# Group sums by TensorE in column tiles, and a forward transform built from its non-negative rows, in a Fourier-layer kernel on one Trainium2 core

## The chip, the cores and the metric

The kernel runs on one core of a Trainium2 chip. The metric is the device time of one execution in microseconds (us), lower is better. The engines are TensorE (PE; its weight loads are shown apart as PEld), VectorE (DVE), ScalarE (ACT), GpSimd (POOL) and SyncE (SP, which only issues DMAs here). All numbers are float32.

## What is computed

Two layers, each `x + conv(groupnorm(x))`, on an image stack x of 8 batches, 32 channels and 128 x 128 pixels. Only the first half of the first layer concerns the change:

```python
def _gn(v, G=32, eps=1e-5):              # v: (8, 32, 128, 128)
    g = v.reshape(B_, H_, W_, G, C_ // G)
    m = jnp.mean(g, axis=(1, 2, 4), keepdims=True)
    s = jnp.var(g, axis=(1, 2, 4), keepdims=True)
    return ((g - m) / jnp.sqrt(s + eps)).reshape(v.shape)

x_ft = symmetric_padding(rfftshift(jnp.fft.rfft2(x, norm='forward')), im_shape, im_shape)
out_ft = jnp.einsum('bixy,ioxy->boxy', x_ft, multiplier)
out = jnp.fft.irfft2(irfftshift(out_ft), s=im_shape, norm='forward')

x = x + _L0_conv_ref(_gn(x), L0_conv_weight_real, L0_conv_weight_imag)
```

The groups of the normalization are four neighbouring image columns, taken over all 32 channels and all 128 rows of a batch. The second layer (an attention over spectra) follows in later stages, which the change does not touch.

## The kernel before

The kernel is a row of stages. Each has its own tiles and semaphores, every engine has its own program (`@block.sync`, `@block.scalar` and so on), and a barrier stands between two stages. Within a stage each engine runs a hardware loop over channels, two channels a round (`u` is 0 or 1, and picks one of two buffers); a wait written `prev2(s, i, u)` is for what happened to the same buffer a round ago. Nothing is sorted by a scheduler: the order on an engine, that of DMAs among them, is the order of the code.

**Stage 0, group statistics (lines 284 to 362).** x is read as 128 partitions of long contiguous runs, in 16 loads of 1 MB (L307). ACT squares each load (L319). DVE adds the load to `s0_sum` (L332) and the squares to `s0_sumsq` (L335), 128x2048 each. When all is added, PE brings the partitions together: 32 matmuls with 128x128 weights and 8 moving columns (L358), then one with the group matrix (L362), and DVE and ACT make the scale and the shift of each group out of it (L338 to L347).

**Stage 1, forward transform (lines 367 to 490).** For each of 32 channels SP loads the images of 8 batches as `s1_x` 128x1024 (L385), in runs of 512 bytes. PE transforms along image rows: 8 matmuls with a 128x128 image as weights and the 256 columns of `g1` (cosines, then sines, of all 128 row frequencies) moving (L401). ACT and DVE copy the product out of PSUM, scaled by the group's factor (L439, L471), and DVE adds the shift (L479). PE then transforms along columns: 16 matmuls of 130 moving columns, one for the real and one for the imaginary part of each batch (L416, L417). ACT and DVE copy the spectrum out of PSUM (L429), and ACT issues two stores of 260 KB to `xs_d` (L454). PE runs one channel ahead with its rows: in a turn it makes the rows of channel c+1, then the columns of channel c. ACT and DVE follow in the same order.

**Stage 2** multiplies the spectra by the mixing weights (L573), which stream in from memory. **Stage 3** transforms back, adds x, which is loaded again by channel (L665), and sums up the next group statistics. The second layer's stages come after line 797.

Of the kernel before, what the change touches and what calls it, by code (L numbers as in the profile page):

```python
# [7 lines left out]
ALU = mybir.AluOpType  # L8
# [23 lines left out]
ROW_C = np.array([c for g in range(4) for c in range(2) for k in range(KQ)])  # L32

# [12 lines left out]
def shape_constants():  # L46
# [25 lines left out]
    for r in range(P):  # L72
# [18 lines left out]
    hf = (np.arange(N) + 64) % N  # L91
    t0 = 2 * np.pi * np.outer(y, hf) / N
    g1 = np.concatenate([np.cos(t0), -np.sin(t0)], 1) / N
# [9 lines left out]
        ("g1", g1), ("g2a", np.concatenate([ar, ai], 1)), ("g2b", np.concatenate([-ai, ar], 1)),  # L103
# [57 lines left out]
def lay_mixer(w_re, w_im):  # L161

    w = np.stack([np.asarray(w_re), np.asarray(w_im)], 0).reshape(2, T, T, 16, 2, 4, 5, 13)
    return np.ascontiguousarray(w.transpose(3, 6, 4, 0, 1, 7, 5, 2)).reshape(16, 5, P, 13 * 4 * T)
# [35 lines left out]
def build(nc, x, w_all, consts, cat, weights, wat, out):  # L200
# [49 lines left out]
    with whole:  # L250
# [33 lines left out]
        with ExitStack() as st:  # L284
            def sb(name, cols):
                return st.enter_context(nc.sbuf_tensor(name, [P, cols], F32))
            SW = 2 * CW
            STEPS = 2 * PIX // SW
            xin = [sb(f"s0_x{u}", SW) for u in range(2)]
            sq = [sb(f"s0_q{u}", SW) for u in range(2)]  # L290
            acc, acq = sb("s0_sum", SW), sb("s0_sumsq", SW)
            x_flat = x.rearrange("b (q t) y w -> (b q) (t y w)", t=2)
            cols, grp, tmp = sb("s0_cols", 16), sb("s0_grp", 16), sb("s0_tmp", 8)
            const_in, zeroed, col_ps = sem("const_in"), sem("s0_zeroed"), sem("s0_col_ps")
            x_in = sem("s0_x_in", 2)
            squared, summed, sqsummed = (sem("s0_" + n, 2, 1) for n in ("squared", "summed", "sqsummed"))
            lk, col_sb, grp_ps, var_ready, root_ready = (
                sem("s0_" + n) for n in ("link", "col_sb", "grp_ps", "var_ready", "root_ready"))
            with nc.Block() as block:
                @block.sync  # L300
                def _(sp):
                    sp.dma_start(cst[:, :], consts).then_inc(const_in, 16)
                    with sp.Fori(0, STEPS // 2) as i:
                        for u in range(2):
                            sp.wait_ge(*prev2(summed, i, u))
                            sp.wait_ge(*prev2(squared, i, u))
                            sp.dma_start(xin[u][:, :], x_flat[:, bass.ds((2 * i + u) * SW, SW)]).then_inc(x_in[u], 16)  # L307

# [4 lines left out]
                @block.scalar  # L313
                def _(act):
                    with act.Fori(0, STEPS // 2) as i:
                        for u in range(2):
                            act.wait_ge(*now(x_in, i, u, 16))
                            act.wait_ge(*prev2(sqsummed, i, u))
                            nc.scalar.activation(sq[u][:, :], xin[u][:, :], ACT.Square).then_inc(squared[u], 1)  # L319
                    act.wait_ge(var_ready, 1)  # L320
                    nc.scalar.activation(gn_scale[:, :], grp[:, 8:16], ACT.Sqrt).then_inc(root_ready, 1)

                @block.vector
                def _(dve):
                    nc.vector.memset(acc[:, :], 0.0).then_inc(zeroed, 1)
                    nc.vector.memset(acq[:, :], 0.0).then_inc(zeroed, 1)
                    dve.wait_ge(zeroed, 2)
                    with dve.Fori(0, STEPS // 2) as i:
                        for u in range(2):
                            dve.wait_ge(*now(x_in, i, u, 16))  # L330
                            dve.wait_ge(*prev(summed, i, u))
                            nc.vector.tensor_tensor(acc[:, :], acc[:, :], xin[u][:, :], ALU.add).then_inc(summed[u], 1)  # L332
                            dve.wait_ge(*now(squared, i, u))
                            dve.wait_ge(*prev(sqsummed, i, u))
                            nc.vector.tensor_tensor(acq[:, :], acq[:, :], sq[u][:, :], ALU.add).then_inc(sqsummed[u], 1)  # L335
                    link = linker(dve, lk)
                    dve.wait_ge(col_ps, 1)
                    link(nc.vector.tensor_copy(cols[:, 0:8], ps[0][:, 0:8]))  # L338
                    nc.vector.tensor_copy(cols[:, 8:16], ps[2][:, 0:8]).then_inc(col_sb, 1)
# [10 lines left out]
                def _(pe):  # L350
                    pe.wait_ge(const_in, 16)
                    for u in range(2):
                        pe.wait_ge(summed[u], done(summed, STEPS // 2))
                        pe.wait_ge(sqsummed[u], done(sqsummed, STEPS // 2))

                    for bank, t in ((0, acc), (2, acq)):
                        for j in range(SW // N):
                            last = nc.tensor.matmul(ps[bank][:, 0:B], t[:, j * N:(j + 1) * N], K("batch"),  # L358
                                                    start=(j == 0), stop=(j == SW // N - 1))
# [7 lines left out]
        with ExitStack() as st:  # L367
# [3 lines left out]
            rowft = [sb(f"s1_rowft{u}", B * 2 * N) for u in range(2)]  # L371
            spec = [sb(f"s1_spec{u}", B * ND) for u in range(2)]
            rf = [t[:, :].rearrange("w (b r) -> w b r", b=B) for t in rowft]
# [5 lines left out]
            with nc.Block() as block:  # L379
# [7 lines left out]
                @block.gpsimd  # L387
                def _(pool):
                    free_all(pool)
# [1842 lines left out]
```

## Time and profile before

| what | value |
|---|---|
| median of 3 runs | 2522.45 us (2502.95 to 2528.25) |
| the profiled execution | 2507.34 us |
| its span, first to last instruction | 2505.7 us |
| stage 0, start to the last instruction of its chain | 0 to 97.5 us |
| stage 1, first load issued to the next stage's start | 100.6 to 338.9 us |
| stages 2 and 3 | 338.9 to about 858 us |
| second layer | about 858 us to the end |

The profile shows one execution. "Busy" is the time in which an engine ran an instruction; issuing a DMA and waiting for a semaphore do not count. The time of an instruction in PE's rows overlaps with that of the next, so PE's pace is read from one start to a later start. A float32 matmul appears as two records. PEclk is the clock granted to TensorE as a share of 2.4 GHz: 1.00 and 0.50 are its two levels, and a value between them is a stretch with some of both.

### The profile page before, as it was taken

The page shows a single profiled execution, that of the slowest core. Times are in us where ns is not written, and L with a number is a line of the kernel's source. Part 1 is how long each engine was busy: PE and PEld are TensorE (multiplying, and loading weights), DVE is VectorE, ACT ScalarE, POOL GpSimd, SP SyncE. Part 2 cuts the span into 40 slices and gives each one's busy share as a digit, 9 for nine tenths or more (in the row PEclk, how much of TensorE's full clock was granted, in tenths as well). Part 3 has the DMA queues.
Part 4 walks back from the last instruction along what each step waited for, and adds up shares of the span by engine and source line. Part 5 has one row for each costly group of instructions (what it writes and reads, how often), then busy time and mean ns, then how long its engine had stood idle before and what let it go on. Part 6 is the DMA issues. An engine that isn't in the chain of part 4 may idle for free. (4 is left out here: it accounts for less than half of the span.)

```text
span 2505.7 us, 106035 instructions
## 1 busy us (share of the span) xinstructions
PE 1822.8 (73%) x43798; PEld 1565.1 (62%) x43798; DVE 1465.8 (58%) x2859; ACT 1106.9 (44%) x2345; POOL 686.9 (27%) x630
## 2 busy tenths in 40 slices
PE   0599945454699599155079999966999499994676
PEld 0599935444699499145046666622789499984665
DVE  9444424344478577899744444422645578875777
ACT  5233335465333266199034444411334255552554
POOL 0000010000355398400033434300011145542444
PEclk9999977878899799555589999988999799997888
DMA  7244459999688487200000000067267343333887
GB/s 246 96 152 152 151 182 336 347 369 363 224 279 289 143 254 231 80 1 0 35 2 0 0 0 0 0 263 282 61 201 241 117 140 126 131 118 135 325 320 293
DMA packets 225691, 418.69 MB, mean 167 GB/s; under 512 B 11872, under 2 KB 147296, under 8 KB 219104
## 3 DMA queue, kind: packets, MB, share of 16 engines
q1 hardware_dynamic: 157792, 283.13, 34.4%
q10 hardware_dynamic: 63232, 117.72, 12.1%
q0 software_dynamic: 4608, 17.04, 1.8%
q8 instruction: 39, 0.64, 0.1%
q14 instruction: 20, 0.16, 0.0%
HBM read 278.77 MB, written 139.07 MB: 167 GB/s over the span
## 5 line engine op out<-in xcount | busy, mean ns | idle before, releaser
L1661 PE MATMUL bank<-cst,s_chunk 128*64 128x128 f32 x1536 | 223.1, 304 | 103.9 <-POOL s_chunk L2090 73.1
L1367 DVE COPY s_hx<-bank 128x512 f32<-128x512 f32 x264 | 170.0, 686 | 198.3 <-PE bank L1315 198.3
L1661 PEld LDWEIGHTS bank<-cst,s_chunk 128*64 128x64 f32 x1536 | 202.0, 196 | 118.4 <-POOL s_chunk L2090 78.6
L573 PE MATMUL bank<-s_mov,s_w 128*32 128x32 f32 x8320 | 142.2, 241 | 162.0 <-DMA s_w<-in_w 126.5
L1367 ACT COPY s_hx<-bank 128x512 f32<-128x512 f32 x264 | 141.8, 589 | 236.1 <-PE bank L1315 236.1
L573 PEld LDWEIGHTS bank<-s_mov,s_w 128*32 128x32 f32 x8320 | 130.4, 136 | 173.8 <-DMA s_w<-in_w 163.6
L1315 PE MATMUL bank<-s_diag,s_col 32*32 32x256 f32 x8448 | 200.0, 390 | 43.5 <-POOL s_diag L1288 33.4
L1662 PE MATMUL bank<-cst,s_chunk 128*64 128x128 f32 x1536 | 222.7, 303 | 0.0
L1671 PE MATMUL bank<-cst,s_half 128*128 128x128 f32 x1536 | 201.1, 286 | 3.5 <-ACT s_half L1679 3.1
L1662 PEld LDWEIGHTS bank<-cst,s_chunk 128*64 128x64 f32 x1536 | 201.6, 195 | 0.0
L1671 PEld LDWEIGHTS bank<-cst,s_half 128*128 128x128 f32 x1536 | 186.1, 198 | 15.2 <-issue 6.9
L1315 PEld LDWEIGHTS bank<-s_diag,s_col 32*32 32x32 f32 x8448 | 110.8, 103 | 100.7 <-issue 75.2
L1679 ACT COPY s_half<-bank 128x512 f32<-128x512 f32 x192 | 105.9, 585 | 120.1 <-DVE s_res L2211 67.5
L1330 PE MATMUL bank<-s_hx,scratch 128*32 128x128 f32 x4224 | 143.4, 276 | 1.0 <-issue 0.6
L840 PE MATMUL bank<-cst,s_rowft 128*32 128x66 f32 x8192 | 134.0, 222 | 5.0 <-DVE s_rowft L853 3.2
L1287 POOL COPY s_col<-spec_u 128x128 f32 (+1 forms) x66 | 19.2, 291 | 431.7 <-DVEq L1418 217.3
L840 PEld LDWEIGHTS bank<-cst,s_rowft 128*32 128x32 f32 x8192 | 123.0, 110 | 13.3 <-DVE s_rowft L853 3.3
L1330 PEld LDWEIGHTS bank<-s_hx,scratch 128*32 128x32 f32 x4224 | 107.7, 110 | 37.0 <-issue 29.1
L1288 POOL TENSOR_TENSOR s_diag<-s_coef,cst 128x1024 f32<-128x1024 f32 x66 | 127.6, 1934 | 0.0
L585 DVE COPY s_mov<-s_raw 64x416 f32<-64x416 f32 x80 | 30.0, 376 | 163.1 <-DMA s_raw<-xs_d 158.3
L401 PE MATMUL bank<-cst,s_x 128*128 128x256 f32 x512 | 117.2, 382 | 9.5 <-DMA s_x<-in_x 9.5
L682 POOL TENSOR_TENSOR s_n<-s_zero,s_d 128x8 f32<-128x8 f32 (+2 forms) x96 | 99.0, 1061 | 77.4 <-DMA s_d<-ds_d 77.4
(341 smaller groups left out, 4380.0 us busy)
## 6 DMA issues: line engine op xcount, KB each, us to landing
s_w<-in_w SPq DMA_DIRECT2D x80, 832.0 KB, 15.7
s_x<-in_x SPq DMA_DIRECT2D x64, 512.0 KB, 4.7
s_x<-x_d SPq DMA_DIRECT2D x64, 512.0 KB, 4.9
s_y<-y_d SPq DMA_DIRECT2D x64, 512.0 KB, 4.8
xs_d<-s_spec ACTq DMA_DIRECT2D x64, 260.0 KB, 2.3
s_raw<-xs_d SPq DMA_DIRECT2D x32, 520.0 KB, 16.9
ds_d<-s_d POOLq DMA_DIRECT2D x32, 520.0 KB, 11.0
s_d<-ds_d SPq DMA_DIRECT2D x32, 520.0 KB, 3.7
```

Of the source, the lines that this page charges most:

```text
L401: last = nc.tensor.matmul(ps[2 * h + k // 2][:, (k % 2) * 256:(k % 2) * 256 + 256], xin[u][:, b * N:(b + 1) * N], K("g1"), start=True, sto ...
L573: last = nc.tensor.matmul(ps[g][32 * q:32 * q + 32, 32 * jj:32 * jj + 32], wv[:, j, q, :], mcol[:, q, j, :], start=True, stop=True, tile_p ...
L682: nc.gpsimd.tensor_tensor(dst, zeros, src, op).then_inc(negated[u], 1)
L840: last = nc.tensor.matmul(o[rows, :], rf[:, 4 * h + k, part * N + 32 * q:part * N + 32 * q + 32], K(name), start=(part == 0), stop=(part = ...
L1288: nc.gpsimd.tensor_tensor(diag[g][:, :].rearrange("p (m k) -> p m k", k=KQ), coef[:, bass.ds(f * 2 * NH, 2 * NH)].unsqueeze(2).broadcast_t ...
L1315: last = nc.tensor.matmul(ps[bank][32 * q:32 * q + 32, 256 * h:256 * h + 256], col[g][rows, c0:c0 + 32], diag[g][rows, 256 * q:256 * q + 256],
L1330: last = nc.tensor.matmul(ps[6][32 * b:32 * b + 32, g * P:(g + 1) * P], probs_t[:, m * 32:(m + 1) * 32], hx[:, m * P:(m + 1) * P], start=( ...
L1367: op(hx5[:, b0:b0 + 2, :, r, :], ps[bank][:, :].rearrange("p (b n c) -> p b n c", b=2, n=8)).then_inc(bank_sb[bank], 1)
L1661: nc.tensor.matmul(bank[0:64, k * N:(k + 1) * N], s, K("inv_re"), start=True, stop=True)
L1662: last = nc.tensor.matmul(bank[64:128, k * N:(k + 1) * N], s, K("inv_im"), start=True, stop=True)
L1671: last = nc.tensor.matmul(bank[:, k * N:(k + 1) * N], half[:, k * N:(k + 1) * N], K("inv_w"), start=True, stop=True)
L1679: nc.scalar.copy(half[:, :], bank[:, :]).then_inc(half_sb[h][u], 1)
```

## The change

Three parts, and their constants.

- **Stage 0.** x comes from the host laid out by channel, (32, 128, 1024), so a channel's load is 128 partitions of 4096 bytes in a row. There are 32 such loads into four buffers. ACT squares the first 512 columns of a load, DVE the other 512. PE then adds over the partitions: four matmuls with a 128x32 block of ones as weights and 512 columns moving, two over x and two over its squares, each on its own 32 columns of the array, collecting over all channels in one PSUM bank. At the end DVE copies this bank out, 16 matmuls of one moving column turn the totals upright, and the rest is as before. The constants are loaded behind the first four loads of x.
- **Stage 1.** `g1` has 128 columns: cosines of row frequencies 0 to 63, one cosine of frequency 64, sines of 1 to 63. The row product is put as even part (cosines) and odd part (sines), two batches of 64 rows side by side, so the column transform takes 4 matmuls for the even and 4 for the odd parts of a channel, of 130 moving columns each. ACT writes the odd product into `s1_cross`, turned by a quarter (its real part from the imaginary one with the sign changed); DVE makes the sum (rows of frequency 0 to 63) and the difference (rows of the negative ones) with two SCALAR_TENSOR_TENSOR instructions per half. POOL then writes the two rows of frequency 64, partitions 0 and 64, with four instructions on one partition each. SP, not ACT, issues the stores, four of 130 KB in runs of 1040 bytes.
- **Stage 3** loads x by channel from the new layout. The mixing weights are laid out on the host in the new order of the rows; stage 2's instructions stay.

```diff
+SPEC_KY = np.array(list(range(64)) + [64] + [-k for k in range(1, 64)])
...
-    hf = (np.arange(N) + 64) % N
-    t0 = 2 * np.pi * np.outer(y, hf) / N
-    g1 = np.concatenate([np.cos(t0), -np.sin(t0)], 1) / N
+    t0 = 2 * np.pi * np.outer(y, SPEC_KY) / N
+    up = 2 * np.pi * np.outer(y, np.arange(64)) / N
+    g1 = np.concatenate([np.cos(up), np.cos(np.pi * y)[:, None], -np.sin(up)[:, 1:]], 1) / N
...
                 @block.sync
                 def _(sp):
+                    for n in range(4):
+                        sp.dma_start(xin[n][:, :], x[n, :, :]).then_inc(x_in[n], 16)
                     sp.dma_start(cst[:, :], consts).then_inc(const_in, 16)
-                    with sp.Fori(0, STEPS // 2) as i:
-                        for u in range(2):
-                            sp.wait_ge(*prev2(summed, i, u))
-                            sp.wait_ge(*prev2(squared, i, u))
-                            sp.dma_start(xin[u][:, :], x_flat[:, bass.ds((2 * i + u) * SW, SW)]).then_inc(x_in[u], 16)
+                    with sp.Fori(1, T // 4) as i:
+                        for n in range(4):
+                            sp.wait_ge(summed[n], i + begins(summed))
+                            sp.dma_start(xin[n][:, :], x[bass.ds(4 * i + n, 1), :, :].rearrange("o y n -> y (o n)")).then_inc(x_in[n], 16)
...
+                    def add_up(i, n, start=False, stop=False):
+                        pe.wait_ge(x_in[n], 16 * (i + 1))
+                        pe.wait_ge(sq_act[n], i + 1)
+                        pe.wait_ge(sq_dve[n], i + 1)
+                        for q, t in enumerate((xin[n], xin[n], sq[n % 2], sq[n % 2])):
+                            last = nc.tensor.matmul(ps[0][32 * q:32 * q + 32, :], K("ones")[:, 0:32], t[:, 512 * (q % 2):512 * (q % 2) + 512],
+                                                    start=start, stop=stop, tile_position=(0, 32 * q))
+                        last.then_inc(summed[n], 1)
...
                 @block.sync
                 def _(sp):
-                    with sp.Fori(0, T // 2) as i:
-                        for u in range(2):
-                            sp.wait_ge(*prev2(row_ps[1], i, u))
-                            sp.dma_start(xin[u][:, :], channel_of(x, 2 * i + u)).then_inc(x_in[u], 16)
+                    def store(i, u):
+                        for h in range(2):
+                            sp.wait_ge(*now(plus[h], i, u))
+                            sp.wait_ge(*now(minus[h], i, u))
+                        sp.wait_ge(*now(edge, i, u, 4))
+                        for f in range(2):
+                            for par in range(2):
+                                p = slice(64 * par, 64 * par + 64)
+                                sp.dma_start(xs_d[64 * f:64 * f + 64, :, bass.ds(2 * i + u, 1), 4 * par:4 * par + 4, :
+                                                  ].rearrange("s c t b j -> s (t c) (b j)"),
+                                             spec[u][p, f * 4 * ND:(f + 1) * 4 * ND].rearrange("p (c n) -> p c n", c=2)
+                                             ).then_inc(stored[u], 16)
+
+                    def load(i, u):
+                        sp.wait_ge(*prev2(row_ps, i, u))
+                        sp.dma_start(xin[u][:, :], laid_channel(x, 2 * i + u)).then_inc(x_in[u], 16)
+                    load(0, 0)
+                    load(0, 1)
+                    with sp.Fori(0, T // 2 - 1) as i:
+                        for u in range(2):
+                            load(i + 1, u)
+                            store(i, u)
...
                 def _(pool):
                     free_all(pool)
+                    with pool.Fori(0, T // 2) as i:
+                        for u in range(2):
+                            for h in range(2):
+                                pool.wait_ge(*now(minus[h], i, u))
+                            pool.sem_inc(edge_begun, 1)
+                            for p in (0, 64):
+                                nc.gpsimd.tensor_copy(sv[u][p:p + 1, 1, :, 0], turned[u][p:p + 1, :, 1]).then_inc(edge[u], 1)
+                                nc.gpsimd.tensor_scalar(sv[u][p:p + 1, 1, :, 1], turned[u][p:p + 1, :, 0], -1.0, None, ALU.mult
+                                                        ).then_inc(edge[u], 1)
...
+                            pe.wait_ge(*now(row_act, i, u))
+                            pe.wait_ge(*now(row_dc, i, u))
                             for h in range(2):
-                                pe.wait_ge(*now(row_ready[h], i, u))
-                                pe.wait_ge(*prev(col_act[h], i, u))
-                                pe.wait_ge(*prev(col_dve[h], i, u))
-                                for k in range(4):
...
+                                pe.wait_ge(*prev(odd_sb[h], i, u))
+                                for k in range(2):
+                                    last = nc.tensor.matmul(pair(h, 6, k), rowft[u][:, 512 + (2 * h + k) * N:512 + (2 * h + k + 1) * N], g2,
+                                                            start=True, stop=True)
+                                last.then_inc(odd_ps[h][u], 1)
+                                pe.wait_ge(*prev(minus[h], i, u))
+                                for k in range(2):
+                                    last = nc.tensor.matmul(pair(h, 4, k), rowft[u][:, (2 * h + k) * N:(2 * h + k + 1) * N], g2,
+                                                            start=True, stop=True)
+                                last.then_inc(even_ps[h][u], 1)
...
+                            for h in range(2):
+                                act.wait_ge(*now(odd_ps[h], i, u))
+                                act.wait_ge(*prev2(minus[h], i, u))
+                                nc.scalar.mul(turned[u][:, h, 0], ps[6 + h][:, ND:2 * ND], -1.0)
+                                nc.scalar.copy(turned[u][:, h, 1], ps[6 + h][:, 0:ND]).then_inc(odd_sb[h][u], 1)
...
+                                dve.wait_ge(*now(odd_sb[h], i, u))
+                                dve.wait_ge(*now(even_ps[h], i, u))
+                                nc.vector.scalar_tensor_tensor(sv[u][:, 0, h], turned[u][:, h], K("above0"), v, ALU.mult, ALU.add
+                                                               ).then_inc(plus[h][u], 1)
+                                nc.vector.scalar_tensor_tensor(sv[u][:, 1, h], turned[u][:, h], -1.0, v, ALU.mult, ALU.add
+                                                               ).then_inc(minus[h][u], 1)
...
-                            sp.dma_start(xin[u][:, :], channel_of(x, 2 * i + u)).then_inc(x_in[u], 16)
+                            sp.dma_start(xin[u][:, :], laid_channel(x, 2 * i + u)).then_inc(x_in[u], 16)
...
-        "in_x": np.ascontiguousarray(inputs["x"]),
+        "in_x": np.ascontiguousarray(np.asarray(inputs["x"]).transpose(1, 2, 0, 3)).reshape(T, N, CW),
```

How the instructions stand now, at the places that matter. On SP, in stage 1, a round held two loads before (`s1_x0` and `s1_x1` are the two input buffers, `s1_row_ps1_0` and `_1` the signals that PE has read them):

```order
L382 ISA
L385 ISA [waits s1_row_ps1_0]
L385 DMA s1_x0<-in_x 128x8x128
L385 ISA [waits s1_row_ps1_1]
L385 DMA s1_x1<-in_x 128x8x128
L382 REGISTER_ALU
```

and holds the stores of the spectra (`s1_spec0`, `s1_spec1`) between them now; `plus` and `minus` are DVE's signals, `edge` is POOL's:

```order
L418 ISA [waits s1_row_ps0]
L418 DMA s1_x0<-in_x 128x1024
L407 ISA [waits s1_plus1_0,s1_minus1_0,s1_minus0_0,s1_plus0_0]
L411 ISA [waits s1_edge0]
L411 DMA xs_d<-s1_spec0 128x1x260
...
L418 ISA [waits s1_row_ps1]
L418 DMA s1_x1<-in_x 128x1024
L411 ISA [waits s1_minus1_1,s1_plus1_1,s1_edge1,s1_minus0_1,s1_plus0_1]
L411 DMA xs_d<-s1_spec1 128x1x260
```

The issue of a load now stands behind the four stores of an earlier channel on the same engine (one of the four is shown for each buffer).

On ACT, in the same stage, a turn was four scaled copies of a channel's rows, two copies of the spectrum before it and two stores:

```order
L439 ACTIVATE s_rowft<-bank,gn_scale 128x256 [waits s1_col_ps0_0,s1_row_ps0_0]
L439 ACTIVATE s_rowft<-bank,gn_scale 128x256
L439 ACTIVATE s_rowft<-bank,gn_scale 128x256 [waits s1_col_ps1_0,s1_row_ps1_0]
L439 ACTIVATE s_rowft<-bank,gn_scale 128x256
L429 COPY s_spec<-bank 128x2x2x65 [waits s1_col_ps0_1,s1_stored1]
L429 COPY s_spec<-bank 128x2x2x65 [waits s1_col_ps1_1]
L454 ISA [waits s1_col_act11,s1_col_dve11,s1_col_dve01,s1_col_act01]
L454 DMA xs_d<-s_spec 128x520
```

and is four copies of half the width and the odd part's quarter turn:

```order
L482 ACTIVATE s_rowft<-bank,gn_scale 128x2x64 [waits s1_even_ps1_0,s1_row_ps0]
L482 ACTIVATE s_rowft<-bank,gn_scale 128x2x64 x3
L493 ACTIVATE s_cross<-bank 128x130 [waits s1_minus0_1,s1_odd_ps0_1,s1_edge1]
L494 COPY s_cross<-bank 128x130
L493 ACTIVATE s_cross<-bank 128x130 [waits s1_minus1_1,s1_odd_ps1_1]
L494 COPY s_cross<-bank 128x130
```

ACT's stores are gone; the odd part of a channel is turned behind the row copies of the next channel, as the spectrum was copied behind them before.

## Rows read from the trace of the kernel before

**Rows 1.** Windows: busy time by engine, granted clock, DMA share and GB/s, four stretches.
```profile
core 0: us, PE busy (x) PEld busy (x) DVE busy (x) ACT busy (x) POOL busy (x), PEclk, DMA share, GB/s
0.00:80.00 80.00, 0.00 (x0) 0.00 (x0) 74.07 (x34) 42.11 (x25) 0.20 (x4) 1.00 0.65 228
80.00:97.60 17.60, 14.40 (x66) 14.23 (x66) 2.23 (x14) 0.21 (x1) 0.00 (x0) 1.00 0.00 0
100.60:334.60 234.00, 226.75 (x1536) 212.22 (x1536) 91.07 (x256) 77.84 (x192) 0.00 (x0) 1.00 0.43 145
700.00:800.00 100.00, 99.07 (x868) 97.58 (x867) 78.97 (x73) 38.20 (x54) 57.35 (x54) 1.00 0.82 285
```

**Rows 2.** Costliest groups of stage 1, PE: busy and mean ns, idle before.
```profile
L401 PE MATMUL bank<-cst,s_x 128*128 128x256 f32 x512 | 117.2, 382 | 9.5 <-DMA s_x<-in_x 9.5
```

**Rows 3.** Timeline, end of stage 0: start, duration, instruction, idle before and releaser.
```profile
77.73 2.28 DVE L335 TENSOR_TENSOR s_sumsq<-s_sumsq,s_q 128x2048 f32<-128x2048 f32 x1
...
93.99 0.17 DVE L338 COPY s_cols<-bank 128x8 f32<-128x8 f32 x1 [13.98 <-PE bank L358]
...
97.36 0.17 DVE L347 TENSOR_SCALAR gn_shift<-gn_shift 128x8 f32<-128x8 f32 x1
100.64 1.02 SPq L385 DMA_DIRECT2D s_x<-in_x  x2
```

**Rows 4.** Timeline of PE, stage 1, two turns.
```profile
201.02 3.62 PE L401 MATMUL bank<-cst,s_x 128*128 128x256 f32 x16
...
208.05 3.62 PE L401 MATMUL bank<-cst,s_x 128*128 128x256 f32 x16
```

**Rows 5.** Timeline of ACT, stage 1, the same turn.
```profile
201.90 0.83 ACTq L454 DMA_DIRECT2D xs_d<-s_spec  x2
202.95 0.84 ACT L439 ACTIVATE s_rowft<-bank,gn_scale 128x256 f32<-128x256 f32 x2 [1.35 <-PE bank L401]
```

**Rows 6.** Timeline, all engines, the start of stage 1.
```profile
104.54 8.72 PE L401 MATMUL bank<-cst,s_x 128*128 128x256 f32 x32 [9.52 <-DMA s_x<-in_x]
108.11 0.84 ACT L439 ACTIVATE s_rowft<-bank,gn_scale 128x256 f32<-128x256 f32 x2 [12.03 <-PE bank L401]
```

**Rows 7.** Timeline of PE, stage 4: four column tiles of 32, 66 moving columns.
```profile
900.75 2.06 PE L840 MATMUL bank<-cst,s_rowft 128*32 128x66 f32 x128
```

**Rows 8.** Groups by form, whole span: POOL copies, narrow to wide.
```profile
L1711 POOL COPY s_chunk<-spec_o 128x264 f32 x32 | 21.6, 676 | 103.1 <-PE bank L1662 102.7 <-POOL s_chunk L1706 0.3
...
L1287 POOL COPY s_col<-spec_u 128x128 f32 x64 | 18.6, 291 | 214.4 <-PE bank L1315 214.4
...
L2090 POOL COPY s_chunk<-const 1x8 f32 x30 | 7.0, 234 | 4.5 <-POOL s_chunk L2086 0.3
```

**Rows 9.** Groups by form: a DVE TENSOR_TENSOR that reads PSUM.
```profile
L770 DVE TENSOR_TENSOR s_x<-bank,s_x 128x512 f32<-128x512 f32 x64 | 44.1, 691 | 33.8 <-PE bank L715 31.9
```

**Rows 10.** Groups by form: an ACT copy out of PSUM.
```profile
L1375 ACT COPY s_flat<-bank 128x128 f32<-128x128 f32 x66 | 17.5, 265 | 18.8 <-PE bank L1330 18.8
```

**Rows 11.** Timeline of ACT, second layer: eight scaled copies of 128 columns.
```profile
2389.26 2.45 ACT L2148 ACTIVATE s_y<-s_y,a_scale 128x128 f32<-128x128 f32 x8 [1.32 <-DMA s_y<-y_d]
```

**Rows 12.** Timeline of DVE, second layer: nine SCALAR_TENSOR_TENSOR of 256 columns.
```profile
1069.09 3.65 DVE L1155 SCALAR_TENSOR_TENSOR scratch<-s_low_v,s_g_i,scratch 128x256 f32<-128x256 f32 x9
```

**Rows 13.** Source line L385: SP's loads of x, ns min/median/max.
```profile
L385 SPq DMA_DIRECT2D s_x<-in_x x32: 372/373/418, 100.6 to 310.2; - x32
```

**Rows 14.** Source line L526: SP's loads of 64 partitions in stage 2.
```profile
L526 SPq DMA_DIRECT2D s_raw<-xs_d x32: 598/614/739, 345.9 to 603.7; - x32
```

**Rows 15.** Source line L876: 512 KB loads in rows of 4 KB.
```profile
DMA to landing us min/median/max: 3.2/3.6/6.0
```

**Rows 16.** Windows of 1 us around a wait of PE, second layer.
```profile
1678.00:1679.00 1.00, 0.28 (x1) 0.28 (x2) 0.00 (x0) 0.00 (x0) 0.00 (x0) 0.50 1.01 426
...
1685.00:1686.00 1.00, 1.00 (x3) 0.38 (x2) 0.51 (x1) 0.53 (x1) 0.00 (x0) 1.00 0.02 8
```

**Rows 17.** Timeline of PE around the same wait.
```profile
1678.72 10.06 PE L1460 MATMUL bank<-s_g,mix_t 128*128 128x512 f32 x16 [3.45 <-DMA s_g<-g_d]
```

More of the change, by code:

```diff
@@ L314, in _ @@
                 def _(act):
-                    with act.Fori(0, STEPS // 2) as i:
-                        for u in range(2):
-                            act.wait_ge(*now(x_in, i, u, 16))
-                            act.wait_ge(*prev2(sqsummed, i, u))
-                            nc.scalar.activation(sq[u][:, :], xin[u][:, :], ACT.Square).then_inc(squared[u], 1)
+                    with act.Fori(0, T // 4) as i:
+                        for n in range(4):
+                            act.wait_ge(x_in[n], 16 * (i + 1))
+                            act.wait_ge(summed[(n + 2) % 4], i + n // 2 + begins(summed))
+                            nc.scalar.activation(sq[n % 2][:, 0:512], xin[n][:, 0:512], ACT.Square).then_inc(sq_act[n], 1)
                     act.wait_ge(var_ready, 1)
@@ L350, in _ @@
                 def _(pe):
-                    pe.wait_ge(const_in, 16)
[L352 to L359, printed above, removed]
+                    def add_up(i, n, start=False, stop=False):
[6 more added lines that the diff above has]
+                        last.then_inc(summed[n], 1)
+                    pe.wait_ge(const_in, 16)
+                    for n in range(4):
+                        add_up(0, n, start=(n == 0))
+                    with pe.Fori(1, T // 4 - 1) as i:
+                        for n in range(4):
+                            add_up(i, n)
+                    for n in range(4):
+                        add_up(T // 4 - 1, n, stop=(n == 3))
+                    pe.wait_ge(summed[3], done(summed, T // 4))
+                    pe.sem_inc(tot_ps, 1)
+                    pe.wait_ge(tot_sb, 1)
+                    for q in range(4):
+                        for k in range(4):
+                            rows = slice(32 * q, 32 * q + 32)
+                            last = nc.tensor.matmul(ps[2 + q][:, k:k + 1], tot[rows, k * N:(k + 1) * N], K("ident")[rows, 32 * q:32 * q + 1],
+                                                    start=True, stop=True, tile_position=(32 * q, 0))
                     last.then_inc(col_ps, 1)
@@ L474, in rows @@
-                        for h in range(2):
-                            dve.wait_ge(*now(row_act[h], i, u))
-                            dve.wait_ge(*now(row_dve[h], i, u))
-                            dc = rf[u][:, 4 * h:4 * h + 4, 64:65]
-                            nc.vector.tensor_tensor(dc, dc, gn_shift[:, 4 * h:4 * h + 4].rearrange("w (b o) -> w b o", o=1),
-                                                    ALU.add).then_inc(row_ready[h][u], 1)
-                    def turn(i, last):
+                        dve.wait_ge(*now(row_ps, i, u))
@@ L483, in turn @@
+                        nc.vector.tensor_tensor(dc, dc, gn_shift[:, :].rearrange("w (b a) -> w b a", b=2), ALU.add).then_inc(row_dc[u], 1)
+                    def turn(i, last_turn):
                         for u in range(2):
-                            if not (last and u):
+                            if not (last_turn and u):
                                 rows(i + u, 1 - u)
-                            dve.wait_ge(*prev2(stored, i, u, 32))
+                            dve.wait_ge(*prev2(stored, i, u, 64))
```

136 lines of the change are left out of this document (58 added, 78 removed).

## The prediction, made before the changed kernel ran

> **What bounds the kernel now.** I read the busy windows first, then the costliest groups of the stretches that the change touches, then their timelines, and last the rows of single operations elsewhere that resemble the new ones. The windows [rows 1] show two different stages. In the first 80 us PE does nothing, DVE is busy for 74 and the DMA engines run at 228 GB/s: DVE, which needs two passes of 2.28 us over each 1 MB load, is the bound. From the last of them, which ends at 80.0, to the first load of stage 1 there is a tail: DVE waits 13.98 us for PE's 32 small matmuls, and the last instruction is at 97.5 [rows 3]. In stage 1 PE is busy throughout at the full clock: a turn takes 208.05 - 201.02 = 7.03 us [rows 4], and in the whole stage PE's waits for loads come to 9.5 us, all ahead of the first matmul [rows 2, 6]. ACT and DVE are busy for a third of it, DMA's share is 0.43. Stage 3 is PE's as well: 99 of 100 us [rows 1]. So stage 0 can gain from less DVE work, stage 1 from less PE work, and stage 3 gains nothing from easier loads of x, since PE hides them; that cover stays, as its instructions do.
>
> **Stage 0.** The two adds on DVE go; DVE and ACT square half a load each, 128x512. A DVE pass over 512 columns took 0.69 [rows 9]. PE's four matmuls have a column tile each. Whether such tiles run side by side is seen in stage 4: 128 records, that is 64 matmuls or 16 groups of four tiles, take 2.06 us for 66 columns, 0.129 a group or 1.95 ns a column [rows 7]; 512 columns make 1.0. One after another they would take 4 x 512 columns at the pace of rows 4 (eight matmuls of 256 columns in 3.45 us, 0.43 each), 3.45. I take 1.0. Of DMA, the next window row that is full shows 426 GB/s [rows 16], so a load of 524 KB costs 1.23 us of transfer at least. Its latency binds sooner: with four buffers, a buffer's loop is the issue (0.37 [rows 13], inside the landing time), landing 3.6 [rows 15], squares 0.69, sums 1.0, and some 0.6 for waits and for the activation table that ACT loads anew each round (an estimate): 5.9 us for four channels. The first four loads and the constants, 3.45 MB, arrive at about 11 us (8.1 of transfer and 2.4 of latency, which is 3.6 less 1.2), the first sums end at 13, seven rounds of 5.9 bring the first buffer to 54, and the other three buffers follow within 4.4: 59. The tail: a copy of 128x512 at 0.69, 16 matmuls at the pace of the old 32 (13.98 us, 0.44 each) 7.0, four small copies at 0.17, and the 3.4 us from the old copies to 97.5: 12. Stage 0 ends at 71 instead of 97.5: **minus 26**. Bounds: 52 for the sums if only bandwidth counts (minus 33), 133 at the end if the tiles queue (plus 35).
>
> **Stage 1, what PE loses.** The moving columns of a channel go from 8 x 256 + 16 x 130 = 4128 to 8 x 128 + 8 x 130 = 2064, so PE would need 3.5 us of the 7.03. ACT (four copies and two turns) and DVE (one 128x512, four of 260 columns) are near 2.5 each. If nothing else stood in the way the stage would halve, some 110 us less. But the loads no longer run free.
>
> **Stage 1, the new loop.** SP issued a load before as soon as PE had read the buffer. Now, in SP's order, the load of channel c+2 stands behind the stores of channel c-1; these wait for POOL's edge rows, which wait for DVE's last difference of c-1, which waits for ACT to turn the odd part of c-1; and ACT does that only behind its row copies of channel c. So the load of c+2 is issued only after a whole chain that begins with the rows of c, and the rows of c+2 wait for it to land. Two channels pass per trip of this loop (the odd and even channels each have one). Its length:
>
> PE's rows of c until ACT starts: 1024 moving columns, the same as four matmuls of 256. At the full clock 202.95 - 201.02 = 1.93 [rows 4, 5]; at the start of the stage, behind a wait of 9.5 us, 108.11 - 104.54 = 3.57 [rows 6]. Which of them? The loop leaves PE idle for some 6 us of each trip. Elsewhere a wait of 3.45 us [rows 17] is followed by a granted clock of 0.50, the lower of the two levels, which is back at 1.00 by 1685 [rows 16]. So I take 3.57.
> The Trainium skill (TensorE: Matmul & The Clock Gate, section "HAM oscillation — how this bites in real kernels") tells of a kernel that pays the slow clock anew in every tile, because each waits for a transfer longer than its matmuls run. By that rule this change would bring the penalty upon itself; rows 16 agree. The sum by it is the one made here; by a clock that stays full it would be 26 us less, which is the first rival below.
> ACT's four scaled copies: eight took 2.45 [rows 11], so 1.22. Two turns at 0.265 [rows 10]: 0.53; those of the second half run beside DVE.
> DVE's four SCALAR_TENSOR_TENSOR: nine of 256 columns took 3.65 [rows 12], 0.41 each; with PSUM as a source I take 1.7 for four (2.8 at most, if each took the 0.69 of twice the columns [rows 9]).
> POOL's four instructions on one partition, 260 columns: no such row. Copies took 0.234 for 1x8, 0.291 for 128x128, 0.676 for 128x264 [rows 8]. I take 0.45, between the line through the first two (0.35) and the last: 1.8 in all; the ends are 0.9 and 2.7.
> SP's four stores: two took 0.83 on ACT's queue [rows 5], the second 0.37 long as in rows 13, so 0.46 from one to the next; 2.0 with the waits ahead. If they cost what 64-partition transfers did, 0.61 [rows 14], it is 2.8.
> The load: 3.6, between 3.2 and 6.0 [rows 15].
> Five hand-overs of semaphores at 0.1, an estimate: from nothing to the 0.21 between four matmuls of 0.43 and ACT's start in rows 4 and 5.
>
> Sum: 3.57 + 1.22 + 0.53 + 1.7 + 1.8 + 2.0 + 3.6 + 0.5 = 14.9 us for two channels, 7.46 each against 7.03. Over 32 channels **plus 14**. The saved PE work is spent on waiting. The moved stores, 4 instead of 2, delay nothing else: the loads are all that stands behind them. In stages 2 and 3 nothing changes that PE or the weight loads wait for: zero.
>
> **Sum.** Minus 26 plus 14 is minus 12. The sum is of the profiled execution, 2507.3 us, which would go to 2495; it lies 15 below the median of the runs shown, and I set the forecast by that median: 2522 - 12 = **2510**, that is no change within 1% (25 us, about what a measurement of this kernel can tell from none). Its own range is 2497 to 2535.
>
> **Rivals.**
> 1. *The clock stays full in stage 1.* 1.64 us less per trip, 16 trips: 26 less, 2484. For it: PE's bursts of two channels in a row might be long enough. Against it: the 3.45 us wait of rows 17, half of the idle time here, was enough for the lower level. 0.16.
> 2. *POOL's edge rows cost what the narrowest copy does*, 0.234: 0.9 per trip less, 14 in all, 2496. For it: one partition only, as there. Against: 260 columns, not 8. 0.16.
> 3. *The load lands late behind the stores (slower).* It goes into the same queue right behind four stores of 130 KB in runs of 1040 bytes; where the landing takes the 6.0 of rows 15, the upper end under company, each trip is 2.4 longer: 38, so 2548. It outweighs stage 0's gain from 4.4 us of landing on, and is slower by 1% from 6.0 on. For it: the same ring of descriptors; against: the stores, at 426 GB/s, need 1.2 us in all and start while SP still issues. 0.13.
> 4. *The column tiles of stage 0 queue.* 133 instead of 71: 62 more, 2572. Rows 7 speak against it. 0.04.
> That the change does not do what it says: the PE work does halve; that it isn't paid out is the forecast itself.
>
> **How the numbers follow.** Forecast 0.51, rivals 0.16, 0.16, 0.13, 0.04. Rivals 1 and 2 are faster by over 1%: 0.32; 3 and 4 slower: 0.17; within: 0.51. The range goes from 2474, past rival 1, to 2546, just short of rival 3, and so takes in the bounds of POOL's, SP's and DVE's terms one at a time.
>
> **What would show it.** Stage 0's last sum near 59 us and its end near 71; four tiles of a channel overlapping in about 1 us. In stage 1: starts of PE's rows in pairs, 15 us from one pair to the next; a granted clock of 0.50 at the head of a pair; PE busy less than two thirds, waiting for `in_x`; SP's load issued right behind the fourth store. The forecast is wrong in its mechanism if loads are issued while POOL still works, or if the rows start every 3.5 to 5 us; wrong in a size if a trip is 13 or 17 us.

## The result, and the profile after

The changed kernel takes 2528.0 us (median of 20 runs, 2521.7 to 2550.2), the kernel before on the same chip 2507.9 us (median of 20, 2498.6 to 2534.8). The ratio is 1.0087, with a 95% interval of 1.0072 to 1.0102: slower by 20 us (the difference of the medians), within 1%, and of the other sign than the forecast. The profiled execution of after has a span of 2526.1 us against 2505.7, 20.4 longer. All of that lies in stages 0 and 1: the next stage starts 20.0 us later (358.9 against 338.9), and what follows is as it was.

The windows of after over stage 0 and stage 1, columns as in [rows 1]:

```profile
0.00:72.80 72.80, 37.99 (x290) 9.31 (x290) 25.12 (x48) 31.81 (x42) 0.20 (x4) 0.98 0.71 249
75.40:354.80 279.40, 162.30 (x1024) 159.22 (x1024) 81.26 (x192) 59.60 (x256) 79.22 (x128) 0.70 0.44 121
```

Stage 0 ends 24.7 us earlier. Stage 1 takes 45 us longer than the 234 of [rows 1], although PE is busy for 162 us instead of 227; its mean granted clock fell to 0.70, and the DMA share is the same, 0.44 against 0.43. No engine is near its limit: the time is spent on waiting.

The costliest groups of after in stage 1, by form (busy us and mean ns, then idle time before them and its releaser):

```profile
L450 PE MATMUL bank<-cst,s_x 128*128 128x128 f32 x512 | 91.7, 353 | 112.7 <-DMA s_x<-in_x 112.7
...
L440 POOL TENSOR_SCALAR s_spec<-s_cross 1x260 f32<-1x260 f32 x64 | 54.5, 852 | 3.4
...
L439 POOL COPY s_spec<-s_cross 1x260 f32<-1x260 f32 x64 | 25.1, 393 | 266.7 <-DVE s_spec L523 264.7
```

L450 is the row transform that was L401: its waits for loads went from the 9.5 us of [rows 2] to 112.7. POOL, which had nothing to do here, is busy for 79 us of the stage and waits for DVE in most of the rest (the 266.7 counts from the start of the program; its first copy starts at 88.5 us), and one of its two kinds of instruction takes 0.852 us.

The timeline of PE, row transforms of five successive channels of after, which answer to [rows 4]:

```profile
166.19 3.78 PE L450 MATMUL bank<-cst,s_x 128*128 128x128 f32 x16 [6.76 <-DMA s_x<-in_x]
...
172.68 1.95 PE L450 MATMUL bank<-cst,s_x 128*128 128x128 f32 x16
...
183.24 3.78 PE L450 MATMUL bank<-cst,s_x 128*128 128x128 f32 x16 [6.82 <-DMA s_x<-in_x]
...
189.74 1.95 PE L450 MATMUL bank<-cst,s_x 128*128 128x128 f32 x16
...
200.23 3.78 PE L450 MATMUL bank<-cst,s_x 128*128 128x128 f32 x16 [6.76 <-DMA s_x<-in_x]
```

They come in pairs, 17.0 us from one pair to the next; at the head of each, PE has waited nearly 7 us for a load and then works at half the pace (3.78 against 1.95 for the same eight matmuls). Before, two channels took 14.06.

One trip of this loop, all engines, from the timeline of after:

```profile
183.24 3.78 PE L450 MATMUL bank<-cst,s_x 128*128 128x128 f32 x16 [6.82 <-DMA s_x<-in_x]
...
187.13 1.14 ACT L482 ACTIVATE s_rowft<-bank,gn_scale 128x128 f32<-128x128 f32 x4 [10.66 <-PE bank L450]
...
188.15 0.30 ACT L493 ACTIVATE s_cross<-bank 128x130 f32<-128x130 f32 x1
...
188.89 0.49 DVE L521 SCALAR_TENSOR_TENSOR s_spec<-s_cross,cst,bank 128x260 f32<-128x260 f32 x1 [0.40 <-PE bank L468]
...
189.49 0.28 ACT L493 ACTIVATE s_cross<-bank 128x130 f32<-128x130 f32 x1 [0.89 <-PE bank L463]
...
190.41 0.42 DVE L523 SCALAR_TENSOR_TENSOR s_spec<-s_cross,bank 128x260 f32<-128x260 f32 x1
...
190.99 0.39 POOL L439 COPY s_spec<-s_cross 1x260 f32<-1x260 f32 x1 [10.45 <-DVE s_spec L523]
...
191.43 0.85 POOL L440 TENSOR_SCALAR s_spec<-s_cross 1x260 f32<-1x260 f32 x1
...
192.81 0.85 POOL L440 TENSOR_SCALAR s_spec<-s_cross 1x260 f32<-1x260 f32 x1
...
193.85 2.71 SPq L411 DMA_DIRECT2D xs_d<-s_spec  x4
...
196.75 0.45 SPq L418 DMA_DIRECT2D s_x<-in_x  x1
...
200.23 3.78 PE L450 MATMUL bank<-cst,s_x 128*128 128x128 f32 x16 [6.76 <-DMA s_x<-in_x]
```

Read downwards, this is one chain: rows, ACT's copies and turns, DVE's differences, POOL's edge rows, SP's four stores, the load, the rows of the next channel with that buffer. Between the copies and the differences it also passes through PE's column transforms: DVE waits 0.40 us for L468 and ACT's second turn 0.89 for L463. Steps of this chain overlap little; the work of the other channel of the pair runs beside it.

The granted clock in the same trip, windows of after:

```profile
176.00:177.00 1.00, 0.42 (x4) 0.23 (x3) 0.95 (x4) 0.47 (x3) 0.61 (x1) 1.00 0.00 0
...
178.00:179.00 1.00, 0.00 (x0) 0.00 (x0) 0.00 (x0) 0.00 (x0) 1.00 (x2) 0.96 0.80 186
179.00:188.00 9.00, 4.76 (x22) 4.76 (x23) 0.69 (x1) 0.86 (x4) 1.40 (x3) 0.50 0.78 214
...
190.00:191.00 1.00, 1.00 (x12) 1.00 (x11) 0.82 (x2) 0.00 (x0) 0.01 (x1) 1.00 0.00 0
```

PE stops at 176.4 and waits until 183.24. The clock falls to its lower level at the end of the microsecond from 178 on, stays there through the first rows and the first columns, and is back at 1.00 by 190. That is what the forecast took from [rows 16] and [rows 17], and it is paid at the head of every pair from 98.4 us on: the first rows take 3.78 us each time.

### The profile page after: what moved, and what is told of

It is laid out like the page before. It is cut to its first block and busy times, and to the rows that moved or that the text cites. A ratio compares the mean times of both kernels' runs of the same rounds, so it can differ in the third digit from the quotient of the medians.

```text
span 2526.1 us, 105871 instructions
## 1 busy us (share of the span) xinstructions
PE 1783.0 (71%) x43510; PEld 1507.3 (60%) x43510; DVE 1398.6 (55%) x2796; ACT 1078.6 (43%) x2425; POOL 763.0 (30%) x758
## 5 line engine op out<-in xcount | busy, mean ns | idle before, releaser
L450 PE MATMUL bank<-cst,s_x 128*128 128x128 f32 x512 | 91.7, 353 | 112.7 <-DMA s_x<-in_x 112.7
L450 PEld LDWEIGHTS bank<-cst,s_x 128*128 128x128 f32 x512 | 85.8, 262 | 115.7 <-DMA s_x<-in_x 115.7
L876 PE MATMUL bank<-cst,s_rowft 128*32 128x66 f32 x8192 | 133.1, 222 | 5.4 <-DVE s_rowft L889 2.8
L876 PEld LDWEIGHTS bank<-cst,s_rowft 128*32 128x32 f32 x8192 | 122.2, 110 | 13.5 <-DVE s_rowft L889 3.0
## 6 DMA issues: line engine op xcount, KB each, us to landing
s_w<-in_w SPq DMA_DIRECT2D x80, 832.0 KB, 15.8
```

What stands on the lines that cost most here:

```text
L450: last = nc.tensor.matmul(ps[2 * u + b // 4][:, (b % 4) * N:(b % 4) * N + N], xin[u][:, b * N:(b + 1) * N], K("g1"), start=True, stop=True)
L876: last = nc.tensor.matmul(o[rows, :], rf[:, 4 * h + k, part * N + 32 * q:part * N + 32 * q + 32], K(name), start=(part == 0), stop=(part = ...
```

## The experiments

The theory from the trace: in stage 1 the round rows, turns, differences, edge rows, stores, load sets the pace, with two channels to a trip. The rivals: an engine's or a queue's own busy time, the landing of the loads, or the clock alone. The first kernel is before with one part of the change, the others are after with one edit, the last with two; ratios are to before, run on the same chip; after has 1.0087. Differences from after are between medians (before's own median was 2507.1 to 2508.7 in these runs). "Trips" are distances between heads of pairs in the trace, as above.

**Stage 0 alone.** Before, with the new stage 0 and the new layout of x; its stage 1 is the old one with loads from that layout, so the stages can be priced apart.

```diff
 stage 0: as in after
 stage 1:
-    sp.dma_start(xin[u][:, :], channel_of(x, 2 * i + u)).then_inc(x_in[u], 16)
+    sp.dma_start(xin[u][:, :], laid_channel(x, 2 * i + u)).then_inc(x_in[u], 16)
```

> The kernel before with the new stage 0 and the new layout of x; stage 1 as it was. If the sum of the prediction holds for stage 0 (measured in the trace: its end moved from 97.5 to 72.8), 25 us below the kernel before, 2483 where that is at 2508. Rival (part of the gain is given back, since stage 1 starts colder or its loads differ): less than 15 below.

Measured: 2483.6 us, ratio 0.9912 (0.9883 to 0.9942). Stage 0 with the new layout is worth 22 us by the ratio, 23 to 24 by the medians; so the new stage 1 costs 2528.0 - 2483.6 = 44 us, as the windows showed (45).

**POOL's edge rows out.** The rows of frequency 64 are not written.

```diff
-for p in (0, 64):
-    nc.gpsimd.tensor_copy(sv[u][p:p + 1, 1, :, 0], ...).then_inc(edge[u], 1)
-    nc.gpsimd.tensor_scalar(sv[u][p:p + 1, 1, :, 1], ..., -1.0, None, ALU.mult).then_inc(edge[u], 1)
+pool.sem_inc(edge[u], 4)
```

> Leaves out POOL's four edge instructions per channel, so the rows of frequency 64 of the spectrum are not written. Theory of the loop (a load of x stands behind the stores, these behind POOL): each trip of two channels, 17.0 us in the trace of the changed kernel, loses the 2.7 us that POOL took in it, to 14.2; 16 trips, 45 us less than the changed kernel, that is about 25 below the kernel before. Rival (PE at its lower clock or the memory traffic bounds stage 1, and the order on SP does not matter): no difference to the changed kernel, about 20 above the kernel before.

Measured: 2475.5 us, 0.9868 (0.9835 to 0.9901). POOL, busy for 79 of 279 us in this stage, is on the round: its 128 small instructions cost 53 us. That is more than their own length on the path, 16 x 2.67 = 43; the mean granted clock of the stage rose as well, from 0.70 to 0.79.

**POOL's multiplications made copies.** This one takes away only what the forecast had not counted in POOL's term; a sign is left out.

```diff
-nc.gpsimd.tensor_scalar(sv[u][p:p + 1, 1, :, 1], turned[u][p:p + 1, :, 0], -1.0, None, ALU.mult).then_inc(edge[u], 1)
+nc.gpsimd.tensor_copy(sv[u][p:p + 1, 1, :, 1], turned[u][p:p + 1, :, 0]).then_inc(edge[u], 1)
```

> Edit: POOL's two TENSOR_SCALAR instructions per channel (times -1) become copies of the same row; nothing else changes. The sign of one part of the rows of frequency 64 is left out. In the trace of after a TENSOR_SCALAR of 1x260 took 0.852 us and a COPY 0.392. Loop theory: 2 x 0.46 = 0.92 us less per trip of two channels, 16 trips, 15 less than after: about 2513, ratio to before 1.002; this is the time that the forecast would have had from POOL's term as it was put (0.45 for each of the four). Rival (POOL is not on the round, its 30% busy share says so): no change against after, 2528, ratio 1.009.

Measured: 2510.5 us, 1.0015 (0.999 to 1.0041), which can't be told from before, and 17 us less than after. Two instructions on one partition each, per channel, make up most of what after loses to before. PE's row transforms in the trace of this kernel:

```profile
178.61 3.54 PE L449 MATMUL bank<-cst,s_x 128*128 128x128 f32 x16 [5.80 <-DMA s_x<-in_x]
...
183.77 1.95 PE L449 MATMUL bank<-cst,s_x 128*128 128x128 f32 x16
...
194.01 3.78 PE L449 MATMUL bank<-cst,s_x 128*128 128x128 f32 x16 [6.51 <-DMA s_x<-in_x]
...
199.97 1.95 PE L449 MATMUL bank<-cst,s_x 128*128 128x128 f32 x16
...
209.56 3.43 PE L449 MATMUL bank<-cst,s_x 128*128 128x128 f32 x16 [5.85 <-DMA s_x<-in_x]
```

The trips are 15.4 and 15.6 us, some 1.5 shorter for 0.92 us of edit. In every second trip of this stretch the slow matmuls end sooner: the second rows of a pair start 5.2 us after the first (183.77 - 178.61), in the other trips 6.0, in after 6.5. So the clock gives back a part of its own when the round shortens; its mean over the stage is 0.79, against 0.70 in after.

**The load between the stores.** `ready` holds SP's waits for plus, minus and edge, `store(i, u, (f,))` the two stores of one f.

```diff
 ready(i, u)
 store(i, u, (0,))
+load(i + 1 + u, 1 - u)
 store(i, u, (1,))
-load(i + 1 + u, 1 - u)
```

> Edit: SP keeps all its waits and its four stores per channel, but issues the load of channel c+2 between the second and the third store of channel c-1 instead of behind the fourth. Loop theory: two stores, 0.69 us from one to the next, leave the round: 1.4 us less per trip, 16 trips, 22 less than after: about 2506, ratio to before 0.999. Rival 1 (the load waits for POOL's signal alone and SP's issues cost nothing that isn't hidden): no change, 2528, ratio 1.009. Rival 2 (the landing is what stores in the same queue disturb): as the two stores behind the load then disturb it as well, about 2528 too, with a longer landing than 3.3 us.

Measured: 2509.2 us, 0.9999 (0.9975 to 1.0022), 19 us less than after. The issue of two stores is on the round too. Rival 2 has a small share, as the landing of the loads shows, first in after, then here:

```profile
DMA to landing us min/median/max: 3.3/3.6/4.7
```
```profile
DMA to landing us min/median/max: 3.4/4.0/5.2
```

The median is 0.4 us longer, and still the trips are 15.6 us in the mean, 1.4 shorter than in after.

**Two stores earlier.** SP issues the stores that need only the plus results ahead of the waits for minus and edge.

```diff
-for h in range(2):
-    sp.wait_ge(*now(plus[h], i, u))
-    sp.wait_ge(*now(minus[h], i, u))
-sp.wait_ge(*now(edge, i, u, 4))
 for f in range(2):
+    for h in range(2):
+        sp.wait_ge(*now((plus, minus)[f][h], i, u))
+    if f == 1:
+        sp.wait_ge(*now(edge, i, u, 4))
     for par in range(2):
```

> SP issues the two stores of the non-negative rows as soon as DVE's sums are there, before it waits for the differences and for POOL; the same four stores. Theory of the loop: two of the four issues, about 0.72 us each from one start to the next, leave the chain: 1.45 per trip, 23 us less than the changed kernel, level with the kernel before (within 5). Rival as above: no difference to the changed kernel, some 20 above the kernel before.

Measured: 2502.3 us, 0.9944 (0.991 to 0.9979), 26 us less than after; the trips are 15.3 us in the mean.

**PE kept busy.** Twenty matmuls on constants, into a bank that is free at that point, behind each second channel.

```diff
+if u == 1:
+    for _ in range(20):
+        nc.tensor.matmul(ps[2][:, 0:128], K("ident"), K("ones"), start=True, stop=True)
```

> Adds 20 matmuls of 128 columns per two channels, whose product nobody reads, where PE waits longest. If PE's lower clock at the head of each pair is a term of the loop, the granted clock stays at 1.00 there, the rows take 2.0 instead of 3.9 us until ACT starts, and DVE no longer waits for PE: about 2.1 per trip, 34 less than the changed kernel, some 13 below the kernel before. Rival (the clock is a consequence of the wait and costs nothing, since the load is late anyway): no difference to the changed kernel, or slower by what the matmuls add.

Measured: 2498.6 us, 0.9958 (0.9941 to 0.9975). More work on PE makes the kernel 29 us faster than after. The window of stage 1 (first load to last store) and two pairs of this kernel:

```profile
78.90:332.00 253.10, 206.83 (x1664) 202.22 (x1664) 79.23 (x192) 58.78 (x256) 79.28 (x128) 0.93 0.49 134
```
```profile
193.51 2.05 PE L450 MATMUL bank<-cst,s_x 128*128 128x128 f32 x16 [2.28 <-DMA s_x<-in_x]
...
208.43 3.16 PE L450 MATMUL bank<-cst,s_x 128*128 128x128 f32 x16 [2.46 <-DMA s_x<-in_x]
...
224.23 2.05 PE L450 MATMUL bank<-cst,s_x 128*128 128x128 f32 x16 [2.29 <-DMA s_x<-in_x]
```

The clock's mean is 0.93 instead of 0.70, and rows that took 3.78 take 2.05 or 3.16. The trips are 14.9 and 15.8 us and still carry two channels each, against 14.06 for two channels before: the clock is a part of the round, not its cause.

**The load one channel earlier.** Same instructions, another order on SP. (The text on record calls the channel of the old order's stores c; in SP's list they are those of c-1.)

```diff
 load(0, 0); load(0, 1)
+load(1, 0)
 Fori i:
-    load(i + 1, 0); store(i, 0); load(i + 1, 1); store(i, 1)
+    load(i + 1, 1); store(i, 0); load(i + 2, 0); store(i, 1)
```

> Edit: in stage 1, SP's list issues the load of channel c+2 ahead of the four stores of channel c-1 (before: stores of c, then load of c+2), so a load stands one channel's stores earlier in the queue; the instructions are the same in number and kind. Loop theory (the round of rows, plus/minus, edge, stores, load sets the pace, two channels to a trip of 17.0 us): the load of a channel no longer waits for the whole chain of the channel two before it, the trip carries three channels instead of two, 17.0/3 = 5.7 us a channel instead of 8.5, about 32 x 2.8 = 90 us less than after: about 2438, ratio to before 0.97. Rival 1 (the four stores' issue on SP or an engine's busy time bounds the stage): no change against after, 2528. Rival 2 (only the clock is at fault): the load comes earlier but the clock stays at 0.50 in half of the time, about 2500.

Measured: 2426.8 us, 0.9687 (0.9668 to 0.9706): 101 us less than after, 81 less than before. PE's rows in its trace:

```profile
180.47 3.79 PE L454 MATMUL bank<-cst,s_x 128*128 128x128 f32 x16 [3.46 <-DMA s_x<-in_x]
...
186.70 1.95 PE L454 MATMUL bank<-cst,s_x 128*128 128x128 f32 x16
...
190.28 1.95 PE L454 MATMUL bank<-cst,s_x 128*128 128x128 f32 x16
...
197.66 3.78 PE L454 MATMUL bank<-cst,s_x 128*128 128x128 f32 x16 [3.64 <-DMA s_x<-in_x]
```

The trip is 17.2 us, hardly changed, but three channels ride in it. The instructions are the same; what changed is how many channels share a round. This refutes the rivals that lay the loss on the busy time of an engine or of a queue, and the clock alone, which was put at 2500. Nor did the loads land sooner:

```profile
DMA to landing us min/median/max: 3.2/3.7/4.7
```

Over the stage the trips run from 14.9 to 17.4 us, 16.5 in the mean, and the mean granted clock is 0.86 against 0.70, so a small part of the 101 us is the clock's.

**Four buffers for x.** Loads run four channels ahead; PE's program, not shown, counts its loads by four as well, with the same instructions.

```diff
-xin = [sb(f"s1_x{u}", CW) for u in range(2)]
+xin = [sb(f"s1_x{u}", CW) for u in range(4)]
...
+sp.wait_ge(*now(row_ps, 2 * k + n // 2, n % 2)); load(k + 1, n); store(2 * k + n // 2, n % 2)
```

> Edit: stage 1 has four x buffers instead of two, and loads run four channels ahead; SP's order is load of c+4 behind the stores of c as in after. Loop theory: a trip of 17.0 us carries four channels, 4.3 us a channel, near the sums of PE's rows (about 3.9 at the low clock) and SP's five issues (about 3.6): 32 x 4.2 = 134 us less than after, about 2395, ratio to before 0.955. Rival 1 (an engine's busy time or SP's issue is the bound already): no change against after, 2528. Rival 2 (the chain from plus/minus to stores holds the pace through s_re and s_im, not x): a part only, about 2480.

Measured: 2410.9 us, 0.9605 (0.9576 to 0.9635), 117 us less than after instead of 134. The granted clock of the stage is 0.95, and the loads hold PE up for 9.4 us in all; a new round shows on DVE (groups of this kernel):

```profile
L523 DVE SCALAR_TENSOR_TENSOR s_spec<-s_cross,cst,bank 128x260 f32<-128x260 f32 x64 | 30.9, 482 | 63.3 <-DMA xs_d<-s_spec 62.8 <-ACT s_cross L496 0.4
```

The first sum of a channel waits until its `s1_spec` buffer, one of two, is stored. Rival 2 of that run is right in this small part (the text on record calls the tiles s_re and s_im; here it is `s1_spec`).

**Four buffers and two stores earlier.** Both edits together.

> Edit: four x buffers as in the run with four, and SP's two stores that need only the plus results go ahead of the waits for minus and edge. Loop theory: with four buffers the round is no longer the bound, so the earlier stores that gave 26 us alone give at most 10 here: about 2390, ratio to before 0.953. Rival (buffers and early stores act on different waits and add up): 2395 - 26 = 2369.

Measured: 2396.5 us, 0.9562 (0.9546 to 0.9578), 111 us less than before: faster than either kernel, with the full computation. The gain over four buffers alone, 14 us, lies between the two expectations; DVE's wait for stores is still 50 us. More `s1_spec` buffers were not tried.

## Why the prediction was wrong

The forecast was minus 12; it is plus 20. The mechanism was the forecast's own, step by step. The step that failed is the sum of the new loop, above all its terms for POOL and for SP's stores: 14.9 us was written, 17.0 is what the trace shows, and 16 trips of 2.1 us are 33 us, about the whole miss of 32. A trip of 17 us is what the forecast itself named as the sign of a wrong size. Its range allowed for the dear end of one term at a time; here two terms lay near their dear ends at once. The terms, from the trip above:

| term | put at | measured |
|---|---|---|
| rows until ACT starts | 3.57 | 3.89 |
| four scaled copies | 1.22 | 1.14 |
| turns and differences (188.27 to 190.83) | 2.23 | 2.56 |
| POOL's four instructions (190.99 to 193.66) | 1.8 | 2.67 |
| SP, first store to the load's issue | 2.0 | 2.90 |
| load to PE | 3.6 | 3.48 |
| hand-overs | 0.5 | 0.35 |
| sum | 14.9 | 17.0 |

- **POOL** was bounded between 0.9 and 2.7, and 1.8 was taken for four instructions of one kind. The rows at hand were all copies; half of the new instructions are not. The copies took 0.392, below the 0.45 that was taken; the multiplications 0.852, above the upper end of 0.68 for one. Made copies, the four bring the time to 2510.5: the difference of kinds alone was worth 17 us.
- **SP.** The source line of the stores in after:

```profile
L411 SPq DMA_DIRECT2D xs_d<-s_spec x128: 528/537/712, 91.4 to 352.3; - x128
```

  0.537 for one, and by the timeline above 2.90 us from the first store to the load. The upper bound (0.61 by [rows 14], 2.8 in all) was the right end; the value was taken from two-dimensional transfers of 128 partitions on another engine's queue [rows 5]. Two stores out of the round give 19 us (the load between the stores) or 26 (two stores earlier).
- **The clock** was right: 3.57 taken, 3.89 found, 0.50 at the head of each pair. Rival 1 priced its absence at 26 us; keeping PE busy gave 29. The low clock reached one term further than the forecast had it: turns and differences wait for PE's columns there, 2.56 us from the end of ACT's copies to the last difference, where the second channel of the pair, at the full clock, needs 1.97 (192.86 to 194.83 in the same timeline). The Trainium skill (TensorE: Matmul & The Clock Gate, section "HAM oscillation — how this bites in real kernels") tells of tiles whose matmuls take less time than the wait for the next transfer. This trace agrees that the slow clock is paid anew in every trip, but here PE works longer than it waits, some 10 us of the 17 against 6.8.
- **The load** lands in 3.48 us behind the stores; rival 3 had no ground (median landing 3.6, at most 4.7). Rival 2 put POOL's rows below the term that was taken; they were above it.
- **Stage 0**: minus 26 forecast; 24.7 in the trace, 22 by the ratio of the kernel that has it alone. Two errors cancelled there: the sums end at 65.9, not 59, and the tail takes 6.9 us, not 12, since the 16 one-column matmuls need 2.5 us, not 7. The sums end later because a buffer's round took 6.85 us instead of 5.9 (seven rounds from 12.10 to 60.06 in the rows below): the loads landed in 4.6 us, not in the 3.6 that was put, as the landing line of L307 shows. Rival 4 is out: a channel's four column tiles take 1.07 us from the first start to the last end (63.40 to 64.47) where 1.0 was put. The landing of the loads, the first sums of channels 0 and 28 (the same buffer), the first and the last rows of the tiles for one channel, and two of the tail:

```profile
DMA to landing us min/median/max: 3.3/4.6/5.6
```
```profile
12.10 1.07 PE L354 MATMUL bank<-s_x,cst 128*32 128x512 f32 x2 [12.10 <-DMA cst<-in_consts]
...
60.06 0.62 PE L354 MATMUL bank<-s_x,cst 128*32 128x512 f32 x2 [0.97 <-ACT s_q L319]
...
63.40 0.62 PE L354 MATMUL bank<-s_x,cst 128*32 128x512 f32 x2 [0.92 <-DVE s_q L329]
...
63.87 0.60 PE L354 MATMUL bank<-s_q,cst 128*32 128x512 f32 x2
...
66.75 2.47 PE L371 MATMUL bank<-cst,s_tot 32*128 32x1 f32 x32 [0.90 <-DVE s_tot L333]
...
72.63 0.17 DVE L345 TENSOR_SCALAR gn_shift<-gn_shift 128x8 f32<-128x8 f32 x1
```

- **The start of the sum**: 2522.45, the median of the three runs shown, lay 14.5 above the median of 20. From 2507.9, minus 12 would have been 2496. The measured time therefore stands closer to the forecast of 2510 than the change of sign deserves: 18 us off, against 32 from 2496. It lies inside the stated range of 2474 to 2546, but on the other side of the kernel before.

A loop that passes each of its steps in sequence adds the errors of all terms with the same weight, times 16. With a price of plus 14 set against minus 26, an error of 14% in the trip was enough to turn the sign.

## What to carry to other kernels

When a change puts an input's load behind the output's store in one queue, write the round down from load to load and ask first how many buffers share it: one more channel in the round was worth 101 us here, while edits of single terms were worth 17 to 53. An engine that is busy for 28% of a stage can be on the path with every instruction it has, so price each kind of instruction from a row of that kind, and where there is none, forecast from the dearer end. Halving PE's work is paid out only where something else can keep PE fed.

## What the runs showed of the hardware

- On GpSimd, with one partition of 260 float32, a copy took 0.392 us and a multiplication by a constant 0.852 (64 of each).
- SP's issue of a store from 64 partitions in runs of 1040 bytes took 0.537 us and stands 0.72 us from the next (2.90 for four), against 0.373 for the loads of [rows 13].
- A round that was made 0.92 us shorter got some 1.5 us shorter in the trace, with PE at the higher clock sooner in about every second trip; twenty matmuls of no use in 16 places made the kernel 29 us faster.
